# V and the attention output projection in three fp32r passes, with their splits and a new order of the attention units

### What does this kernel compute?

```python
x = layer_norm(hidden, ln1_w, ln1_b)
q = heads(x @ q_w + q_b); k = heads(ctx @ k_w + k_b); v = heads(ctx @ v_w + v_b)
attn = softmax(where(mask, q @ k.T / sqrt(32), lowest))
hidden = merge(attn @ v) @ cproj_w + cproj_b + hidden
y = gelu_tanh(layer_norm(hidden, ln2_w, ln2_b) @ fc_w + fc_b) @ proj_w + proj_b
return hidden + y
```

### What does the change do?

V and c are computed in three fp32r passes; their operands (the context, wv, wc, the attention output) are split into high and low parts on ScalarE, VectorE and GpSimd. V's bias is added with the copy out of PSUM. V's first half is cut into four pieces placed between the first Q and score blocks, the fourth K block and the fourth Q block are made earlier, the loads are reordered. The inverse of the sums is spread by VectorE instead of ScalarE, transposed into bank 0 in a step of its own, and the scaled output goes to SBUF. c's pieces come in units 2 to 6 and behind them, both halves in one bank. GpSimd adds proj's bias later. MLP tiles have 15 own places and 8 taken over.

```diff
-OWN = 23
+OWN = 15
...
+        ctx_hi, ctx_lo = [sb(n, [P, KT, LK], fp32r) for n in ("ctx_hi", "ctx_lo")]
...
-        att = sb("att", [P, QT, G, P], fp32)
...
+        att = sb("att", [P, 2, P], fp32)
+        att_hi, att_lo = [sb(n, [P, QT, G, P], fp32r) for n in ("att_hi", "att_lo")]
...
-        wv_sb = sb("wv_sb", [P, KT, D], fp32, w_at[2])
-        wc_sb = sb("wc_sb", [P, KT, D], fp32)
+        w_at.append(at(4 * TILE))
+        wv_sb, wv_lo = [sb(n, [P, KT, D], t, w_at[2]) for n, t in (("wv_sb", fp32), ("wv_lo", fp32r))]
+        wv_hi = sb("wv_hi", [P, KT, D], fp32r, w_at[3])
+        wc_hi, wc_lo, wc_raw, *_ = weight("wc", [P, KT, D])
...
-        PV_BANK = [6] * (UNITS - 1) + [4]
+        PV_BANK = 6
+        INV_BANK = 0
...
-        C_BANK = (7, 3)
-        PT_BANKS = [(4, 5)] * (UNITS - 1) + [(0, 1)]
-        Y_BANKS = ((2, 7), (7, 6))
...
+        C_BANK = 7
+        PT_BANKS = (4, 5)
+        Y_BANKS = ((2, 3), (7, 6))
...
             load_ctx(0)
             load_wk(0)
             load_ctx(1)
             load_wk(1)
+            sp.dma_start(cols[:, :], cols_in).then_inc(s["cols_loaded"], 16)
+            load_wk(2)
             load_x(0)
             load_x(1)
-            load_wk(2)
-            sp.dma_start(cols[:, :], cols_in).then_inc(s["cols_loaded"], 16)
             sp.dma_start(mask_raw[0:1, :], mask).then_inc(s["mask_loaded"], 16)
             load_wk(3)
+            load_wv(0)
             load_wq(0)
-            for k in range(KT):
-                sp.dma_start(wv_sb[:, k], wv[k]).then_inc(wv_loaded[k], 16)
+            for k in range(1, KT):
+                load_wv(k)
             load_wq(1)
+            with nc.allow_non_contiguous_dma(reason="a row repeated on every partition"):
+                sp.dma_start(rows[:, 0:1, :], rows_in[:, 0:1, :].to_broadcast([P, 1, D])).then_inc(s["v_row_loaded"], 16)
             load_wq(2)
             load_wq(3)
-            sp.dma_start(wc_sb[:, :, :], wc).then_inc(s["wc_loaded"], 16)
+            sp.dma_start(wc_raw[:, :, :], wc).then_inc(s["wc_loaded"], 16)
             with nc.allow_non_contiguous_dma(reason="rows repeated on every partition"):
-                sp.dma_start(rows[:, :, :], rows_in.to_broadcast([P, 2, D])).then_inc(s["rows_loaded"], 16)
+                sp.dma_start(rows[:, 1:3, :], rows_in[:, 1:3, :].to_broadcast([P, 2, D])).then_inc(s["rows_loaded"], 16)
             for j, (kind, i) in enumerate(STREAM):
...
+            for k in range(KT):
+                pool.wait_ge(s["wv_split_hi"], k + 1)
+                pool.tensor_tensor(wv_lo[:, k], wv_sb[:, k], wv_hi[:, k].bitcast(fp32), ALU.subtract).then_inc(s["wv_split_lo"], 1)
...
-            tile_low(EARLY)
-            tile_low(EARLY + 1)
+            def att_low(u):
+                t, g = unit(u)
+                pool.wait_ge(s["att_split_hi"], u + 1)
+                pool.tensor_tensor(att_lo[:, t, g, :], att[:, u % 2, :], att_hi[:, t, g, :].bitcast(fp32),
+                                   ALU.subtract).then_inc(s["att_split_lo"], 1)
+            for k in range(KT):
+                pool.wait_ge(s["wc_split_hi"], k + 1)
+                pool.tensor_tensor(wc_lo[:, k], wc_raw[:, k], wc_hi[:, k].bitcast(fp32), ALU.subtract).then_inc(s["wc_split_lo"], 1)
+                if k == 1:
+                    att_low(0)
+            for u in range(1, 5):
+                att_low(u)
+                if u in (2, 3):
+                    tile_low(EARLY + u - 2)
+            att_low(5)
...
             ln2_rstd(0)
+            att_low(UNITS - 2)
+            att_low(UNITS - 1)
             tile_low(READY - 1)
...
-            add_proj_bias(0)
...
                 if j == READY + 3:
+                    add_proj_bias(0)
+                if j == READY + 7:
                     add_proj_bias(1)
...
+            def attention_high(u):
+                t, g = unit(u)
+                act.wait_ge(s["att_made"], u + 1)
+                act.activation(att_hi[:, t, g, :], att[:, u % 2, :], ACT.Copy).then_inc(s["att_split_hi"], 1)
             def copy_inverse(u):
-                act.wait_ge(s["pv_mm"], u + 1)
-                need(act, "att_scaled", u)
-                act.activation(inv_t[:, :], psum[:, PV_BANK[u], P:2 * P], ACT.Copy).then_inc(s["inv_copied"], 1)
-            def attention_out(u):
-                t, g = unit(u)
-                act.wait_ge(s["att_scaled"], u + 1)
-                act.activation(att[:, t, g, :], psum[:, PV_BANK[u], 0:P], ACT.Identity,
-                               bias=cols[:, VB + g:VB + g + 1]).then_inc(s["att_made"], 1)
+                act.wait_ge(s["inv_tr"], u + 1)
+                need(act, "att_made", u - 1)
+                act.activation(inv_t[:, u % 2, :], psum[:, INV_BANK, LK:LK + P], ACT.Copy).then_inc(s["inv_copied"], 1)
...
+            def ctx_high(n):
+                act.wait_ge(ctx_loaded[n], 16)
+                act.activation(ctx_hi[:, 2 * n:2 * n + 2, :], ctx_sb[:, 2 * n:2 * n + 2, :], ACT.Copy).then_inc(s["ctx_split_hi"], 1)
+            def wv_high(k):
+                act.wait_ge(wv_loaded[k], 16)
+                act.activation(wv_hi[:, k], wv_sb[:, k], ACT.Copy).then_inc(s["wv_split_hi"], 1)
+            ctx_high(0)
+            ctx_high(1)
             act.wait_ge(s["cols_loaded"], 16)
             k_high(0)
             k_high(1)
             k_high(2)
+            wv_high(0)
+            k_high(3)
...
-            k_high(3)
+            wv_high(1)
+            wv_high(2)
             q_high(0)
+            wv_high(3)
             exps(0, range(GH))
-            spread_inverse(0)
             q_high(1)
             exps(1, range(GH))
             copy_probs_t(0, 0)
-            spread_inverse(1)
+            copy_inverse(0)
             q_high(2)
+            q_high(3)
+            for k in range(KT):
+                act.wait_ge(s["wc_loaded"], 16)
+                act.activation(wc_hi[:, k], wc_raw[:, k], ACT.Copy).then_inc(s["wc_split_hi"], 1)
             for u in range(1, UNITS - 1):
-                exps(u + 1, range(0, 3))
-                copy_inverse(u - 1)
-                exps(u + 1, range(3, GH))
-                attention_out(u - 1)
-                if u == 1:
-                    q_high(3)
-                if u == UNITS - 2:
-                    act.activation(act_scratch[:, :], ident[:, 0:1], ACT.Gelu_apprx_tanh)
-                spread_inverse(u + 1)
+                exps(u + 1, range(GH))
+                copy_inverse(u)
+                attention_high(u - 1)
                 copy_probs_t(u, 0)
                 if 2 <= u < 4:
                     tile_high(EARLY + u - 2)
-            copy_probs_t(UNITS - 2, 1)
             copy_probs_t(UNITS - 1, 0)
-            copy_inverse(UNITS - 2)
-            attention_out(UNITS - 2)
+            copy_inverse(UNITS - 1)
+            attention_high(UNITS - 2)
             affine_y(0)
...
+            act.activation(act_scratch[:, :], ident[:, 0:1], ACT.Gelu_apprx_tanh)
...
             def invert_sums(u):
                 dve.wait_ge(s["probs_made"], u * GH + GH)
-                need(dve, "inv_spread", u - 1)
+                need(dve, "inv_tr", u - 1)
                 dve.reciprocal(inv_sum[:, u % 2, :], sums[:, u % 2, :]).then_inc(s["sums_inverted"], 1)
+                dve.wait_ge(s["sums_inverted"], u + 1)
+                dve.tensor_copy(inv_wide[:, u % 2], inv_sum[:, u % 2, :].rearrange("p (h o) -> p h o", o=1).to_broadcast([P, GH, HD])).then_inc(s["inv_spread"], 1)
             def scale_attention(u):
-                bank = psum[:, PV_BANK[u], 0:P]
+                t, g = unit(u)
+                dve.wait_ge(s["pv_mm"], u + 1)
                 dve.wait_ge(s["inv_copied"], u + 1)
-                dve.tensor_tensor(bank, bank, inv_t[:, :], ALU.mult).then_inc(s["att_scaled"], 1)
+                need(dve, "att_split_lo", u - 1)
+                dve.tensor_tensor(att[:, u % 2, :], psum[:, PV_BANK, 0:P], inv_t[:, u % 2, :], ALU.mult).then_inc(s["att_made"], 1)
...
             def copy_values(t):
                 dve.wait_ge(s["v_mm"], t + 1)
-                dve.tensor_copy(values[:, t, :], psum[:, V_BANK, :]).then_inc(s["v_copied"], 1)
+                dve.wait_ge(s["v_row_loaded"], 16)
+                dve.tensor_tensor(values[:, t, :], psum[:, V_BANK, :], v_bias, ALU.add).then_inc(s["v_copied"], 1)
+            for n in range(2):
+                half = slice(2 * n, 2 * n + 2)
+                dve.wait_ge(s["ctx_split_hi"], n + 1)
+                dve.tensor_tensor(ctx_lo[:, half, :], ctx_sb[:, half, :], ctx_hi[:, half, :].bitcast(fp32),
+                                  ALU.subtract).then_inc(s["ctx_split_lo"], 1)
+            dve.wait_ge(s["cols_loaded"], 16)
+            k_low(0)
...
+            k_low(1)
...
-            dve.wait_ge(s["cols_loaded"], 16)
-            k_low(0)
-            k_low(1)
+            k_low(2)
...
-            k_low(2)
+            k_low(3)
...
-            k_low(3)
...
             q_low(0)
             scores_out(0)
+            q_low(1)
```

(165 more changed lines are left out.)

12 lines of the change are left out of this document (1 added, 11 removed).

### What did one profiled run look like?

The page is one execution under the profiler, slowest core; times in us unless marked ns, Lnnn a source line. Parts: engine busy times, 40 slices in busy tenths (PEclk is TensorE's granted clock), DMA queues, the critical chain, the costliest instruction groups (busy, mean ns, idle before and its releaser), DMA issues.

```text
span 113.1 us, 2192 instructions; the slowest of 8 cores (112.0 to 113.1 us)
## 1 busy us (share of the span) xinstructions
PE 102.8 (91%) x775; PEld 80.3 (71%) x775; DVE 57.4 (51%) x167; ACT 65.7 (58%) x186; POOL 31.7 (28%) x32
## 2 busy tenths in 40 slices
PE   6995997989999998989969869999999999999980
PEld 6973874458548655665546749999999999999860
DVE  0004873528244875579561788888554444211360
ACT  5000541725509699999978539999666666322200
POOL 3000400026000013400102433999974444400000
PEclk9999999999999999999999999999999999999999
DMA  2989999999999999100000000820000000000014
GB/s 83 218 192 347 283 344 349 227 329 372 335 330 316 304 321 343 67 0 0 0 6 0 0 0 12 195 78 0 3 0 0 0 3 6 0 0 0 0 39 146
DMA packets 7788, 14.84 MB, mean 131 GB/s; under 512 B 994, under 2 KB 1250, under 8 KB 7650
## 3 DMA queue, kind: packets, MB, share of 16 engines
q1 hardware_dynamic: 7778, 14.71, 42.2%
HBM read 14.18 MB, written 0.52 MB: 130 GB/s over the span
## 4 chain that ended last, share of the span: by engine, by line
PE 64%; ACT 14%; DMA 7%; DVE 5%; issue 4%; SPq 2%; POOL 0%; ACTq 0%; DVEq 0%
ACT probs L324 8%; DMA wk_sb<-wk 7%; PE psum L663 6%; PE psum L675 6%; PE psum L800 6%; PE psum L802 6%; PE psum L801 6%; PE psum L632 6%; PE psum L633 6%; PE psum L634 6%; PE psum L648 3%; PE psum L782 3%; PE psum L694 2%; ACT probs_t L331 2%; PE psum L750 2%
## 5 line engine op out<-in xcount | busy, mean ns | idle before, releaser
L282 POOL TENSOR_TENSOR w_proj_lo<-w_proj_raw,w_proj_hi 128x512 fp32r<-128x512 f32 x15 | 21.6, 1455 | 29.6 <-ACT w_proj_hi L371 29.6
L324 ACT ACTIVATE probs<-probs,negmax 128x256 f32<-128x256 f32 x32 | 15.9, 497 | 7.9 <-DVE negmax L475 7.6
L380 ACT ACTIVATE h_hi<-psum,cols 128x256 fp32r<-128x256 f32 (+1 forms) x19 | 8.5, 447 | 13.4 <-PE psum L634 12.4
L513 DVE TENSOR_TENSOR h_lo<-psum,h_hi 128x256 fp32r<-128x256 f32 (+1 forms) x19 | 7.1, 380 | 17.9 <-ACT psum L381 17.5
L633 PE MATMUL psum<-y_lo,w_fc_hi 128*128 128x256 f32 x52 | 14.6, 282 | 0.0
L632 PE MATMUL psum<-y_hi,w_fc_hi 128*128 128x256 f32 x52 | 14.6, 281 | 0.0
L634 PE MATMUL psum<-y_hi,w_fc_lo 128*128 128x256 f32 x52 | 14.5, 279 | 0.0
L800 PE MATMUL psum<-w_proj_hi,h_hi 128*128 128x512 f32 x30 | 12.1, 403 | 0.4 <-DVE h_lo L513 0.4
L475 DVE CUSTOM_DVE_ANT_0 probs<-psum,mask_row 128x256 f32<-128x256 f32 x32 | 11.6, 420 | 1.1 <-PE psum L694 1.1
L520 DVE TENSOR_TENSOR w_fc_lo<-w_fc_raw,w_fc_hi 128x512 fp32r<-128x512 f32 x12 | 11.0, 915 | 1.8 <-ACT w_fc_hi L371 0.8
L802 PE MATMUL psum<-w_proj_hi,h_lo 128*128 128x512 f32 x30 | 11.8, 394 | 0.0
(11 more groups left out here) (84 smaller groups left out, 183.1 us busy)
## 6 DMA issues: line engine op xcount, KB each, us to landing
w_fc_raw<-fc SPq DMA_DIRECT2D x16, 256.0 KB, 11.6
w_proj_raw<-proj SPq DMA_DIRECT2D x16, 256.0 KB, 11.0
wk_sb<-wk SPq DMA_DIRECT2D x4, 256.0 KB, 6.3
wq_sb<-wq SPq DMA_DIRECT2D x4, 256.0 KB, 8.6
wv_sb<-wv SPq DMA_DIRECT2D x4, 256.0 KB, 8.7
wc_sb<-wc SPq DMA_DIRECT2D x1, 1024.0 KB, 11.9
ctx_sb<-ctx_t SPq DMA_DIRECT2D x2, 256.0 KB, 3.9
res<-x SPq DMA_DIRECT2D x2, 256.0 KB, 7.3
```

The costliest lines, as they stand in the source:

```text
L282: pool.tensor_tensor(lo[:], raw[:], hi[:].bitcast(fp32), ALU.subtract).then_inc(s["tile_low_pool"], 1)
L324: act.activation(probs[:, u % 2, hh, :], probs[:, u % 2, hh, :], ACT.Exp, bias=negmax[:, u % 2, hh:hh + 1], scale=-1.0, accum_out=sums[:, ...
```

### What were the times without the change?

| what | value |
|---|---|
| time, median of 3 runs | 114.59 us (114.42 to 114.93) |
| the profiled execution, its own time | 114.9 us |
| its span, slowest core (of 112.0 to 113.1) | 113.1 us |
| granted TensorE clock | 1.00 |
| busy of the span: TensorE / VectorE / ScalarE / GpSimd | 91% / 51% / 58% / 28% |

### What was predicted before the run?

TensorE sets the pace to the third scores and from the MLP on, ScalarE between; 1.6 + 0.5 + 1.0 + 1.3 - 1.8 + 0.3 - 0.5 + 0.9 = 3.3 us gives 111.0 us, range 109.2 to 113.4.

### Did it help?

The edit cost 11.3% of the run time.

The changed kernel took 128.27 us in the median of 4 runs (127.92 to 130.34), the kernel before 114.63 us beside it. The ratio is 1.1125, with a 95% interval of 1.1075 to 1.1176: 11% slower. The profiled execution took 127.92 us with a span of 126.0 us, against 113.1 us.

The account below looks back on a forecast made before the run.

Parts of the forecast that it names:

- the MLP stage: From the first MLP tile of the main loop: TensorE busy again, the diff changes nothing, all gain must come before.
- V in three passes: First stage, TensorE: each half of V falls from 3.63 to 2.8 us, 1.6 us gained in all.
- V's pieces in the waits for the split of q: First stage: pieces of V fill TensorE's waits for the split of q, some 0.5 us twice, booked as 0.5.
- Attention units, 3.4 to about 3.1 us: Second stage: ScalarE loses the inverse's spread, so a unit takes about 3.1 us; four units give 1 us.
- Conversions of c's weights on ScalarE: Just ahead of the third unit: four conversions of 0.52 us, 2.1 us, partly paid by earlier q; booked at -1.8 us.
- the subtractions on GpSimd: Attention units: GpSimd's four subtractions of 1.28 us run beside the units, with no cost in the sum.
- 1.0 - 1.8: Attention units: 1.0 us gained from shorter units, 1.8 us lost to ScalarE's conversions of c's weights.
- Tail: After the units: c's last pieces take 0.70 instead of 0.87 us, 0.3 us gained; waits for splits cost about 0.5 us.
- 0.3 - 0.5 + 1.3 + 0.9: Gains: c's faster pieces 0.3, table load off the chain 1.3, second normalisation 0.9 us; loss: split waits 0.5 us.
- The term of 0.9 us: Tail: second normalisation, 1.50 us beside GpSimd's bias add, gets 0.9 us back once that add is moved away.
- Own places for 15 tiles instead of 23: MLP tiles: the last nine load later, but still far ahead of their use.
- a way to a slower kernel: Ahead of first and third score blocks: splits starve TensorE, some 6 us against gains of 5, 115.6 us; slower 0.08.

### Why was the prediction wrong?

The forecast was 111.0 us, faster; it measured 128.27 us, slower. Two causes, by size.

**The clock, about 10 us of 13.6: the main cause.** The prediction priced every term with durations taken at a granted clock of 1.00 and had no term for the clock itself. That left-out term is the step that failed. In the changed kernel the clock fell to 0.81 of 2.4 GHz at 13 us on six of eight cores and stayed there; these took 124.2 to 126.0 us, the one core that kept 1.00 took 114.7 us in the same execution. The prediction said that the MLP stage, unchanged by the diff, would take what it took. From the start of the second norm's last transposes to the end, the core at 1.00 took 114.7 - 68.08 = 46.6 us (before: 46.3 us), the core at 0.81 took 126.0 - 74.12 = 51.9 us. The clock that had fallen by 14 us thus cost 5.3 us in the MLP stage alone, whose products are the same.

What brings the fall: not the fp32r products of V, the first of which ran 2 to 4 us later, and V's splits aren't needed for it, since with these and V's three passes taken out four cores still fell. With wk's third block loaded earlier and the fourth K block put ahead of x's transposes, and nothing else changed, the kernel before fell to 0.81 on two cores at 13 us; with that early order taken back and all splits kept, no core of the change fell to 0.81 before its MLP stage. Over all kernels, those with the fourth K block ahead of x's transposes had an early fall to 0.81 on two to six cores in seven of eight profiles, those without it in none of three. In the change as first run TensorE was kept busy with K products from about 7.5 to 15 us with pauses of half a microsecond or none; before, it changed to x's transposes in between and mostly paused for 0.5 to 1.4 us ahead of the third block. A dense run isn't enough by itself: with the dense order alone two more cores had no pause at all and kept 1.00, and one profile of the unaltered change had no early fall. That a pause would keep the clock up isn't shown, as the wait added for it made pauses of at most 0.8 us.

That the fall lasts for 110 us was seen only in the first comparison. On three other chips, where the variants and the unaltered change were run, the early falls lasted from about 3 to 16 us, and the change was 2.4% slower (interval 1.5% to 3.3%) and 3.4% (3.0% to 3.9%) where the ratio was taken. There the kernel before stood at mean clocks of 0.96 to 0.985 on four or eight cores; two variants of it, with the earlier load alone and with the dense K order, had 0.81 for 10 to 16 us in the MLP stage on four. Why the clock stayed down in one place and came back in the others is open.

The Trainium skill, "TensorE: Matmul & The Clock Gate", section "Seeing it yourself", tells of a third clock state of 13/16, set by a peak-current limit for a whole die once three of its cores run dense matmuls, held while the load lasts. The value 0.81, the dense load ahead of it and the hold to the end agree with that. Here the traces show pairs of cores, not dies: 4 and 5 stayed up while 6 and 7 stood at 0.82; and on the other chips the clock came back to 1.00 in the midst of the MLP stage, under the same load. There the measurement decides.

**At full clock the change doesn't pay either, where -3.6 us was forecast** (the prediction's terms add up to -3.3 us). Four cores that kept 1.000, in two executions, took 112.7 to 114.7 us, the eight cores before 112.0 to 113.1 us. The terms, on the core with 114.7 us, which took 112.3 us before (+2.4 us):

- V in three passes: 3.63 to 2.8 us for each half was forecast, 2.82 us measured. Right, 0.8 us each.
- V's pieces in the waits for the split of q, 0.5 us back: the first scores came 1.87 us later, 1.4 us of them for two pieces of V that now stand ahead of them, so on equal work 0.5 us late instead of early. The term left out that x is loaded behind wk's third block (its statistics start at 11.09 us, on the slowest core before at 9.91 us) and that its two normalisations, 0.55 us each before, took 1.95 us together, the second beside GpSimd's subtraction for wv. In the first unit TensorE also waited 1.45 us for the inverse. All of V's gain is spent by the third scores: they come 1.90 us late, and the fourth Q block, now ahead of them, is 1.8 us of that.
- Attention units, 3.4 to about 3.1 us: the failed step of this part. It counted ScalarE's work and not the loop through the other engines. TensorE waited seven times, 7.2 us in all, for VectorE's spread copy of the inverse, where before it lost 0.2 us there. A unit took 3.77 us in the later units: scores 0.66, VectorE taking them 1.5, inverse and its spread 0.45, its transpose by TensorE 0.15, the transposes of the probabilities 0.97, and then the next scores. The spread went from ScalarE, which was the pace, to a place in VectorE's and TensorE's order that made those two the pace. With the inverse moved ahead of the next scores on VectorE, units took 3.6 us with one of 4.7 us, and there was no gain (121.36 us, beside 119.37 us of the unaltered change): scores then waited 0.2 to 1.1 us for the copy of an earlier inverse, a wait that the change had also added.
- Conversions of c's weights on ScalarE, -1.8 us: they took 34.44 to 36.52 us, 2.1 us as forecast. But TensorE's hole of 2.61 us in the second unit didn't end with them. It ended with VectorE's spread copy, which stood behind the taking of the third scores and which c's other half, the subtractions on GpSimd, stretched from 0.23 to 1.16 us; the prediction let these run beside the units at no price. In seven of eight cores the clock was near the lower level at some time between 36 and 44 us, which no core was before. From the third to the eighth scores the core lost 2.5 us, on equal work 3.6 us; forecast was 1.0 - 1.8, a loss of 0.8 us.
- Tail: from the eighth scores to the last transposes of the second norm 13.54 us instead of 15.93 us, 2.4 us won; forecast were 0.3 - 0.5 + 1.3 + 0.9 = 2.0 us. The total is near by luck in part: one of c's five pieces there (0.87 us) had moved into the units, so on equal work 1.5 us were won. The term of 0.9 us was right: the second normalisation took 0.55 us instead of 1.50 us.
- Own places for 15 tiles instead of 23: no wait in the MLP stage, TensorE was busy 39.50 of 40 us from 72 to 112 us; right.

The prediction named a way to a slower kernel: the splits starve TensorE, 115.6 us. That is near what the core at full clock showed, but by another path: the price counted eight conversions on ScalarE ahead of the third scores, where the diff puts six, and most of the waits were for the inverse on VectorE. It isn't what the measured time was made of.

### What carries over to other kernels?

A row's duration holds for its clock. When a change packs an early stage of an eight-core kernel tighter, look at the granted clock of each core first: one stretch of uninterrupted products can be paid for in every stage behind it, and on another chip hardly at all. When work is moved off the engine that sets the pace of a loop, add up the loop through the other engines in their program order, with every wait that the move brings. And before two marks of a reordered kernel are subtracted, count what work now stands ahead of each.

### What did the hardware show that wasn't expected?

The clock fell to 0.81 and came back for pairs of cores (0 and 1, 2 and 3, 4 and 5, 6 and 7) in all profiled executions with such falls; falls to near the lower level came core by core (core 5 alone of its pair at 38 us in the first profile). An fp32 copy of 128x128 on VectorE took 0.23 us alone and up to 1.16 us beside a GpSimd subtraction of 128x512. The same two kernels stood at 1.1125, 1.0241 and 1.0342 to each other in three comparisons.
